# The WKV stage over four units, with a gap scan and sums taken on TensorE

### Which function is being tuned?

```python
x = x + _L0_xattn_ref(ctx_2048, ctx_2048, _layernorm(x, axis=-1), ...)      # long convolution
x = x + _L0_ffn_ref(_layernorm(x, axis=-1), ...)                             # 16 experts, weighted
x = x + _L1_xattn_ref(8, 128, 256, time_decay, time_first, _layernorm(x, axis=-1), ctx_2048)
x = x + _L1_ffn_ref(_layernorm(x, axis=-1), ...)                             # 32 experts, top 4

def _L1_xattn_ref(batch_size, seq_len, embedding_dim, time_decay, time_first, k, v):
    w, u = -exp(time_decay), time_first
    aa, bb, pp = 0, 0, -1e38                      # each [B=8, C=256]
    def step((aa, bb, pp), (kt, vt)):             # scanned over T=128
        ww = u + kt
        q = maximum(pp, ww)
        e1, e2 = exp(pp - q), exp(ww - q)
        y_t = (e1 * aa + e2 * vt) / (e1 * bb + e2)
        ww2 = pp + w
        q2 = maximum(ww2, kt)
        e1b, e2b = exp(ww2 - q2), exp(kt - q2)
        return (e1b * aa + e2b * vt, e1b * bb + e2b, q2), y_t
```

### Which lines change?

The stage is cut into four units (two halves of batches x two halves of channels), each 128 partitions x 512 columns. Instead of transposing the tokens, TensorE multiplies them with DIFF, a matrix with 1 on the diagonal and -1 beside it, which gives each key minus the key before it. A scan with min and add over these steps gives the gap between the running maximum and the key, from which all exponents follow; the old max scan, its decay table and the stage's tensor work on GpSimd go. The denominator and the numerator are each summed in a PSUM bank of their own by two fp32 products with the identity as weights, the second shifted by one column. ScalarE is given one table set by hand at the start, after its Sqrt, and takes Exp, Ln, Relu and Identity from then on. The refinement of the reciprocal is folded into three instructions. The result goes back through transposes in two halves, so that the first half's add and statistics precede the last two quotients. In the diff below the removed lines of the stage are left out, since the kernel before shows them.

```diff
@@ -39,8 +39,8 @@
 CWR = 3
 NT1 = E1
 NTOK = NB * P
-T1 = P + 1
-LOW = -1e38
+HIGH = 1e38
+TOP = 30.0
 UNUSED = 8192.0
 GR = 8
 RING = 4
@@ -91,6 +91,7 @@
         IDENT = sb("IDENT", [P, P])
         UPPER = sb("UPPER", [P, P])
         ONES = sb("ONES", [P, P])
+        DIFF = sb("DIFF", [P, P])
         IOTA = sb("IOTA", [P, P])
         VAL = sb("VAL", [P, K0, NB])
         IOTA1 = sb("IOTA1", [P, P])
@@ -101,6 +102,8 @@
         RES1 = sb("RES1", [P, NB * E1])
         RES8 = sb("RES8", [P, E1 * NB])
         DEC = sb("DEC", [P, KT])
+        LIFT = sb("LIFT", [P, KT])
+        TOPS = sb("TOPS", [P, 1])
         FIRST = sb("FIRST", [P, KT])
         STAT = sb("STAT", [P, NB, 6])
         MV = sb("MV", [P, NB, 2])
@@ -305,6 +308,9 @@
                         times_q(h // 2 - 2)
                 times_q(OFF - 1)
 
+                p_link(nc.gpsimd.affine_select(out=DIFF[:, :], in_=IDENT[:, :], compare_op=ALU.not_equal, fill=-1.0,
+                                               base=1, pattern=[[-1, P]], channel_multiplier=1))
+                p_link(nc.gpsimd.memset(TOPS[:, :], TOP))
                 p_link(nc.gpsimd.memset(UPPER[:, :], 1.0))
 
                 p_link(nc.gpsimd.affine_select(out=UPPER[:, :], in_=UPPER[:, :], compare_op=ALU.is_ge, fill=0.0,
@@ -329,8 +335,6 @@
                 features_out(act, a_tp, a_qt, XNT)
                 act.wait_ge(loaded_small, 96)
                 nc.scalar.activation(DEC[:, :], TD[:, :], ACT.Exp).then_inc(a_dec, 1)
-                act.wait_ge(a_dec, 1)
-                nc.scalar.mul(DEC[:, :], DEC[:, :], -1.0).then_inc(a_dec, 1)
                 for j in range(OFF):
                     act.wait_ge(a_conv, 4 * j + 4)
                     if j >= 2:
@@ -1483,22 +1487,32 @@
         ring_w1 = [sem(f"ring_up{i}") for i in range(WR // 2)]
         ring_w2 = [sem(f"ring_down{i}") for i in range(WR2 // 4)]
         zero_rows = sem("zero_rows")
...
+        c_std = sem("c_std"); c_var = sem("c_var"); c_xn = sem("c_xn"); c_tp = sem("c_tp"); c_step = sem("c_step")
+        c_pad = sem("c_pad"); c_lift = sem("c_lift"); c_gap = sem("c_gap"); c_relu = sem("c_relu")
+        c_exp = sem("c_exp"); c_den = sem("c_den"); c_ln = sem("c_ln"); c_guess = sem("c_guess")
+        c_y = sem("c_y"); c_over = sem("c_over"); c_bb = sem("c_bb"); c_ve = sem("c_ve"); c_num = sem("c_num"); c_back = sem("c_back"); c_added = sem("c_added"); c_zero = sem("c_zero")
+        UN = 2 * KT
         with ExitStack() as sc:
             def cb(name):
...
+                return sc.enter_context(nc.sbuf_tensor(name, [P, UN, NB // 2, P], F32))
+            STEP = cb("STEP"); GAP = cb("GAP"); BELOW = cb("BELOW"); E1B = cb("E1B"); E2B = cb("E2B"); EE = cb("EE")
+            BB = cb("BB"); VB = cb("VB"); AA = cb("AA"); VE = cb("VE"); TT = cb("TT"); GUESS = cb("GUESS")
+            YF = cb("YF")
             ZR = sc.enter_context(nc.sbuf_tensor("ZR", [P, 1024], F32))
             block = sc.enter_context(nc.Block())
+            def unit(a, u):
+                return a[:, u, :, :].rearrange("p b t -> p (b t)")
+            def den_bank(u):
+                return (4, 6, 0, 2)[u]
+            def values(u):
+                h, k = u // KT, u % KT
+                return CT[:, k, 4 * h:4 * h + 4, :]
             @block.sync
             def _(sp):
@@ -1515,116 +1529,168 @@
             @block.gpsimd
             def _(gp):
                 nc.gpsimd.memset(ZR[:, :], 0.0).then_inc(c_zero, 1)
...
+                nc.gpsimd.tensor_scalar(LIFT[:, :], FIRST[:, :], -1.0, TOP, ALU.mult, ALU.add).then_inc(c_lift, 1)
+                nc.gpsimd.memset(STEP[:, :, :, 0:1], HIGH).then_inc(c_pad, 1)
+                nc.gpsimd.memset(EE[:, :, :, 0:1], 1.0).then_inc(c_pad, 1)
                 gp.wait_ge(zero_rows, 16 * 8)
             @block.scalar
             def _(act):
                 act.wait_ge(c_var, 1)
                 nc.scalar.activation(STD[:, :], STD[:, :], ACT.Sqrt).then_inc(c_std, 1)
...
+                nc.scalar.preload_act_table_set("natural_log_exp_and_others")
+                def steps_out(u):
+                    act.wait_ge(c_tp, u + 1)
+                    nc.scalar.activation(STEP[:, u, :, 1:], PS[:, u, :].rearrange("p (b t) -> p b t", t=P)[:, :, 1:],
+                                         ACT.Identity, bias=DEC[:, u % KT:u % KT + 1]).then_inc(c_step, 1)
+                def factors(u):
+                    act.wait_ge(c_gap, u + 1)
+                    nc.scalar.activation(unit(BELOW, u), unit(GAP, u), ACT.Relu, scale=-1.0).then_inc(c_relu, 1)
+                    nc.scalar.activation(unit(E1B, u), unit(GAP, u), ACT.Relu).then_inc(c_relu, 1)
+                    act.wait_ge(c_relu, 3 * u + 2)
+                    nc.scalar.activation(unit(E2B, u), unit(BELOW, u), ACT.Exp, scale=-1.0).then_inc(c_exp, 1)
+                    nc.scalar.activation(unit(E1B, u), unit(E1B, u), ACT.Exp, scale=-1.0).then_inc(c_exp, 1)
+                    act.wait_ge(c_over, u + 1)
+                    if u == 0:
+                        act.wait_ge(c_lift, 1)
+                    nc.scalar.activation(EE[:, u, :, 1:], EE[:, u, :, 1:], ACT.Relu,
+                                         bias=LIFT[:, u % KT:u % KT + 1], scale=-1.0).then_inc(c_relu, 1)
+                    act.wait_ge(c_relu, 3 * u + 3)
+                    nc.scalar.activation(EE[:, u, :, 1:], EE[:, u, :, 1:], ACT.Exp, bias=TOPS[:, 0:1],
+                                         scale=-1.0).then_inc(c_exp, 1)
+                def reciprocal(u):
+                    act.wait_ge(c_den, u + 1)
+                    nc.scalar.activation(unit(GUESS, u), PS[:, den_bank(u), :], ACT.Ln).then_inc(c_ln, 1)
+                    act.wait_ge(c_ln, u + 1)
+                    nc.scalar.activation(unit(GUESS, u), unit(GUESS, u), ACT.Exp, scale=-1.0).then_inc(c_guess, 1)
+                for u in range(UN):
+                    steps_out(u)
+                factors(0)
+                for u in range(1, UN):
+                    factors(u)
+                    reciprocal(u - 1)
+                reciprocal(UN - 1)
             @block.vector
             def _(dve):
                 deviations(dve, 1e-5, c_std, c_var)
                 normalize(XN, c_xn)
...
+                dve.wait_ge(c_zero, 1)
+                dve.wait_ge(c_pad, 2)
+                def gaps(u):
+                    dve.wait_ge(c_step, u + 1)
+                    nc.vector.tensor_tensor_scan(unit(GAP, u), ZR[:, 0:4 * P], unit(STEP, u), 0.0,
+                                                 ALU.min, ALU.add).then_inc(c_gap, 1)
+                def excess(u):
+                    dve.wait_ge(c_relu, 3 * u + 1)
+                    nc.vector.tensor_tensor(EE[:, u, :, 1:], PS[:, u, :].rearrange("p (b t) -> p b t", t=P)[:, :, 1:],
+                                            BELOW[:, u, :, 0:P - 1], ALU.subtract).then_inc(c_over, 1)
+                def sums(u):
+                    dve.wait_ge(c_exp, 3 * u + 2)
+                    nc.vector.tensor_tensor_scan(unit(BB, u), unit(E1B, u), unit(E2B, u), 0.0,
+                                                 ALU.mult, ALU.add).then_inc(c_bb, 1)
+                    v_link(nc.vector.tensor_tensor(VB[:, u, :, :], E2B[:, u, :, :], values(u), ALU.mult))
+                    v_do(nc.vector.tensor_tensor_scan(unit(AA, u), unit(E1B, u), unit(VB, u), 0.0, ALU.mult, ALU.add))
+                    dve.wait_ge(c_exp, 3 * u + 3)
+                    v_link(nc.vector.tensor_tensor(VE[:, u, :, :], EE[:, u, :, :], values(u), ALU.mult))
+                    nc.vector.engine_nop().then_inc(c_ve, 1)
+                def quotient(u):
+                    dve.wait_ge(c_guess, u + 1)
+                    v_do(nc.vector.scalar_tensor_tensor(unit(TT, u), PS[:, den_bank(u), :], -1.0, unit(GUESS, u),
+                                                        ALU.mult, ALU.mult))
+                    dve.wait_ge(c_num, u + 1)
+                    v_do(nc.vector.tensor_tensor(unit(AA, u), PS[:, den_bank(u) + 1, :], unit(GUESS, u), ALU.mult))
+                    v_sync()
+                    nc.vector.scalar_tensor_tensor(unit(YF, u), unit(TT, u), 2.0, unit(AA, u),
+                                                   ALU.add, ALU.mult).then_inc(c_y, 1)
+                def add_pairs(h):
+                    for n in (2 * h, 2 * h + 1):
+                        dve.wait_ge(c_back, n + 1)
+                        nc.vector.tensor_tensor(X[:, 2 * n:2 * n + 2, :],
+                                                PS[:, 4 + n, :].rearrange("p (b c) -> p b c", b=2),
+                                                X[:, 2 * n:2 * n + 2, :], ALU.add).then_inc(c_added, 1)
+                    for n in (2 * h, 2 * h + 1):
+                        dve.wait_ge(c_added, n + 1)
+                        tile_statistics(2 * n)
+                        tile_statistics(2 * n + 1)
+                gaps(0)
+                gaps(1)
+                excess(0)
+                gaps(2)
+                gaps(3)
```

(59 more changed lines are left out.)

### Where does the old version spend its time?

How to read it: one execution, slowest core, us unless ns; L and a number is a source line. 1 busy time by engine, 2 the same in 40 slices (tenths; PEclk the granted TensorE clock), 3 DMA queues, 4 the chain that set the end, 5 groups by cost and what they waited for, 6 DMA issues and landing times. The chain is left out here.

```text
span 582.9 us, 7082 instructions
## 1 busy us (share of the span) xinstructions
PE 440.0 (75%) x2364; PEld 372.7 (64%) x2364; DVE 330.1 (57%) x534; ACT 236.0 (40%) x470; POOL 256.2 (44%) x225
## 2 busy tenths in 40 slices
PE   0899469999999999999951002099999997879830
PEld 0544259888888888888841002089999886679720
DVE  4799965444444444444377999828810174655406
ACT  1311064433333333333236550365354485766510
POOL 4399330033323232323213770434247267776536
PEclk9999969999999999999986555579999998997865
DMA  8700010184343333411019200020012067997565
GB/s 298 258 2 0 1 54 2 51 225 118 118 126 127 82 110 127 125 50 61 1 68 353 66 1 0 0 73 1 1 51 63 1 186 246 280 291 249 158 220 172
DMA packets 23582, 64.34 MB, mean 110 GB/s; under 512 B 3597, under 2 KB 10902, under 8 KB 22499
## 3 DMA queue, kind: packets, MB, share of 16 engines
q1 hardware_dynamic: 19611, 55.58, 29.7%
q0 software_dynamic: 3072, 8.12, 4.3%
q10 hardware_dynamic: 864, 0.19, 0.2%
HBM read 53.60 MB, written 10.55 MB: 110 GB/s over the span
## 5 line engine op out<-in xcount | busy, mean ns | idle before, releaser
L513 POOL TENSOR_TENSOR SGW<-SGF,CWB 128x512 f32<-128x512 f32 x44 | 60.2, 1367 | 147.8 <-ACT SGF L533 117.1
L677 PE MATMUL PS<-XHI,WHI 128*128 128x512 f32 x200 | 79.0, 395 | 1.2 <-DVE HF L581 0.8
L677 PE MATMUL PS<-XLO,WHI 128*128 128x512 f32 x200 | 78.6, 393 | 0.0
L677 PE MATMUL PS<-XHI,WLO 128*128 128x512 f32 x200 | 78.1, 390 | 0.0
L539 ACT ACTIVATE HHI<-HF 128x512 fp32r<-128x512 f32 x50 | 31.6, 632 | 110.7 <-DVE HF L581 69.3
L581 DVE TENSOR_TENSOR HF<-SGW,PS 128x512 f32<-128x512 f32 x44 | 30.3, 688 | 72.9 <-POOL SGW L513 72.9
L690 PE MATMUL PS<-WHI,HLO 128*128 128x256 f32 x200 | 56.6, 283 | 0.0
L690 PE MATMUL PS<-WLO,HHI 128*128 128x256 f32 x200 | 56.6, 283 | 0.0
L690 PE MATMUL PS<-WHI,HHI 128*128 128x256 f32 x200 | 56.5, 283 | 0.0
L174 PE MATMUL PS<-IDENT,XN 128*128 128x128 f32 x64 | 14.4, 417 | 51.6 <-DVEq L165 34.7
L588 DVE TENSOR_TENSOR HLO<-HF,HHI 128x512 fp32r<-128x512 f32 x50 | 34.6, 692 | 32.8 <-ACT HHI L539 32.1
(11 more groups left out here) (218 smaller groups left out, 1100.0 us busy)
## 6 DMA issues: line engine op xcount, KB each, us to landing
W<-in_w SPq DMA_DIRECT2D x24, 704.0 KB, 5.8
WRAW<-in_wall SPq DMA_DIRECT2D x25, 384.0 KB, 4.5
CWB<-cw_rows SPq DMA_DIRECT2D x8, 512.0 KB, 3.8
y_rows<-ZR SPq DMA_DIRECT2D x8, 512.0 KB, 5.4
TOEP<-in_toep SPq DMA_DIRECT2D x4, 512.0 KB, 11.1
CWB<-cw_rows SPq DMA_DIRECT2D x4, 448.0 KB, 3.7
CWB<-cw_rows SPq DMA_DIRECT2D x4, 384.0 KB, 3.8
SW<-in_sw SPq DMA_DIRECT2D x1, 1408.0 KB
```

The costliest lines, as they stand in the source:

```text
L513: nc.gpsimd.tensor_tensor(SGW[:, n % 2, :], SGF[:, n % 2, :], CWB[:, y % CWR, h * HT:(h + 1) * HT], ALU.mult).then_inc(f_weighted, 1)
L677: last = nc.tensor.matmul(PS[:, bank, :], w[:, n // 2 % WCH, at:at + P], a[:, k, tokens(n), :].rearrange("p b t -> p (b t)"), start=(m == ...
```

### How fast was the old version?

| | |
|---|---|
| measured time, median of 3 | 583.39 us (582.76 to 583.7) |
| the profiled execution's own time | 585.19 us |
| its span in the profile | 582.9 us |
| busy: PE, DVE, ACT, POOL | 440.0, 330.1, 236.0, 256.2 us |
| the WKV stage in the timeline | 301.73 us (first instruction) to 364.74 us (last statistics) |
| busy in the slice 315 to 330 us: PE, DVE, ACT, POOL | 0.00, 14.88, 10.72, 7.91 us |
| busy in the slice 330 to 350 us: PE, DVE, ACT, POOL | 0.00, 19.76, 8.91, 16.19 us |

### What was predicted before the run?

VectorE, at its uncontended rate, was taken to bound the WKV stage: 30.5 us of work, 6 us of waits, 2.8 us of adds and statistics, then 3.8 us more. With 15.5 us taken off, the forecast was 568.0 us, range 563.0 to 573.5.

### Did it help?

The kernel now needs 3.2% less time.

The kernel after takes 564.76 us (median of 4, 564.14 to 566.84) against 583.55 us (median of 4), a ratio of 0.968 with a 95% interval of 0.9645 to 0.9715: 18.8 us faster. The forecast was 568.0 us, in a range of 563.0 to 573.5.

The account below looks back on a forecast made before the run.

Parts of the forecast that it names:

- VectorE sets the pace, and GpSimd slows it; count it undisturbed.: WKV stage: VectorE counted at its uncontended rate, 7.6 us a unit, 30.5 us for four; a scan 2.31 us undisturbed, 4.16 beside GpSimd.
- VectorE waits some 6 us: 4 us for the first factors from ScalarE and 2 us for the sums.: WKV stage: VectorE waits some 4 us while ScalarE copies all four units out first, and 2 us for sums from PSUM.
- 30.5 + 6 + 2.8: First scan to last quotient: 30.5 us of VectorE, 6 us of waits, 2.8 us for the first half's adds and statistics.
- Laid out in order: WKV stage: first scan at 307.6 us, last quotient about 347 us, end near 350.7 instead of 364.7 us, 14 us sooner.
- the better end: WKV stage: 17 us sooner where the waits overlap better, against 14 us at the cautious end.
- the choice of 15.5 us: WKV stage: 15.5 us taken off, between the cautious 14 us and the better 17 us.
- The clock is at 0.50, so the products with DIFF take 1.7 us a unit.: Start of WKV stage: TensorE's clock at 0.50, DIFF products about 1.7 us a unit, first scan possible near 307.6 us.
- What follows just shifts.: Program behind the WKV stage: it only moves earlier, with no gain counted beyond the 15.5 us.
- A way to slower: Whole kernel: the chance of a slower result was put at 0.03.

### Why was the prediction right, and where it was off?

**The main cause of the measured 18.8 us.** VectorE sets the pace of the stage, and the change both stops GpSimd's reads beside it and leaves it less to do. In the kernel before VectorE was busy 48.8 us with 6 scans and 16 element-wise operations that take 33.4 us undisturbed (6 x 2.31 + 16 x 1.22), so some 15.4 us were lost beside 27.4 us of GpSimd work. In the kernel after, the stretch from the first scan to the last quotient keeps VectorE busy for 31.8 us, 2.7 us of it for adds and statistics that used to come later, so 29.1 us for the same task. Of the 19.7 us that VectorE is spared, some 15 us are thus the delay beside GpSimd, and some 4 us are less work. One operation of the kernel before shows the delay, first beside GpSimd and then without it:

```profile
343.96 3.03 POOL L1541 TENSOR_TENSOR E2B<-E2B,XN 128x1024 f32<-128x1024 f32 x1
345.00 3.08 DVE L1615 TENSOR_TENSOR KB<-KB,KX 128x1024 f32<-128x1024 f32 x1
346.96 3.33 POOL L1532 TENSOR_TENSOR KX<-XN,CT 128x1024 f32<-128x1024 f32 x1
...
353.92 1.22 DVE L1615 TENSOR_TENSOR KB<-KB,KX 128x1024 f32<-128x1024 f32 x1
```

Three runs show the cause. With eight GpSimd products of 128x1024 put beside the new stage, used by nothing, the kernel took 578.9 us and not 564.8 us. With 24.1 us of GpSimd memsets in their place, which read nothing, it took 563.5 us. With GpSimd's work of the old kernel moved to VectorE, eight operations more, it took 578.0 us and not 583.1 us.

**Where the 18.1 us of the stage lie.** The first scan starts 6.2 us into the stage and not 7.7 us (1.5 us). From there to the last quotient pass 35.3 us and not 49.4 us (14.0 us). Behind it come 3.9 us and not 6.4 us (2.6 us), as half of the adds and statistics are done by then.

**The path from 63.5 to 45.4 us of stage, step by step.** Moving GpSimd's eight operations to VectorE: 63.50 to 57.05 us, so 6.5 us. The gap scan over four units with one table, but with the denominator and the numerator added up by VectorE: 50.24 us, 6.8 us more. There VectorE and GpSimd together have 32 element-wise operations of 512 columns, where the old kernel had 24 of 1024: 8,192 columns fewer. This step is a bundle, and how much of it the finer units bring and how much the new arithmetic is not shown. The sums on TensorE: 45.39 us, 4.9 us more, for eight additions of 0.68 us, 5.4 us, taken off VectorE. No single step is the whole. Stopping the reads without the rewrite brought only about a third, 6.5 of 18.1 us, since eight operations of 1.2 us came onto VectorE with it; the shares hold for this order of steps only. The other way round, 24.0 us of GpSimd products put beside the new stage take back 12.7 us of it.

**"VectorE sets the pace, and GpSimd slows it; count it undisturbed."** Right. The forecast had 1.17 us for a scan (half of 2.31 us is 1.16), 0.68 us for an element-wise operation, and 30.5 us for the 36 operations (at these prices 30.4). Recorded were 1.22 and 0.67 to 0.69 us, but in an unbroken row the next operation starts some 0.1 us before the recorded end: a scan at 314.80 us and the next operation at 315.94, a quotient's first step at 322.77 and its second at 323.37. So VectorE was busy only 31.8 us in the stretch from the first scan to the last quotient, which also holds the first half's two adds and four statistics; the forecast had 33.3 us for the same. SBUF is the on-chip memory that holds the tiles, and PSUM is the one that TensorE writes. Which operations are slowed, and by what, is what the runs show: beside GpSimd products a scan of two tiles took 3.24 us and not 1.22 us, an operation of one PSUM and one SBUF input stayed at 0.66 us, and beside 24.1 us of GpSimd memsets the kernel took 563.5 us.

**"VectorE waits some 6 us: 4 us for the first factors from ScalarE and 2 us for the sums."** Too much: this is the term that was mis-sized most. VectorE was idle 3.6 us of that stretch of 35.3 us: 1.7 us for the first factors, 1.4 us ahead of the first half's way back, the rest in small pieces. One reason why the first factors came sooner is that TensorE's clock rose under the products with DIFF (told below), so that ScalarE had all four units copied out at 310.1 us; at 1.7 us a unit it would have been some 2 us later, an estimate from the start of the first copy at 306.18 us. A run in which these products took 5.95 us and not 5.28 us (the one with the sums on VectorE) stood idle there for 1.46 and 0.64 us and not for 1.08 and 0.64 us, which agrees.

No quotient waited for its sum. But the 1.4 us are the sums' doing. The transposes of the first half's result stand on TensorE behind the four products of the third unit's sums. These started only at 329.11 us, after 3.6 us of idling and at a granted clock of 0.50, and filled TensorE up to 335.27 us; the result to be transposed was ready at 331.0 us, and VectorE stood still until 335.90 us. At 0.86 us a product they would have been done near 332.6 us, before VectorE was free at 334.55 us (an estimate). They started late because they wait until VectorE has read the steps of all four units (its last such read started at 328.38 us), though the third unit's two banks held only those of the first two. No run tried the weaker wait.

The stretch was forecast at 39.3 us (30.5 + 6 + 2.8). With 2.4 us less waiting and 1.5 us less work it is 4 us shorter; the way back behind it took 3.4 us up to the last statistics and not 3.8 us. Laid out in order the forecast had 14.0 us off the stage, gave 17 us as the better end and took 15.5 us without a sum of its own; measured were 18.1 us, beyond that better end. So the choice of 15.5 us hid a part of the error of the layout, and the time came out 3.2 us below the forecast 568.0 us.

**"The clock is at 0.50, so the products with DIFF take 1.7 us a unit."** Right for the start only. The 1.7 us are an estimate: twice the 0.86 us between the two products of 512 columns in rows 2, where the granted clock was 1.00 (51.7 to 53.6 us). The granted clock was 0.50 from 301 to 305 us, 0.73 from 305 to 309 us and 0.91 from 309 to 315 us, after TensorE had been busy without a pause from 304.07 to 309.35 us. ScalarE could copy the first unit at 306.18 us, the second 1.4 us later and the others 0.9 us apart. The first scan started 6.2 us into the stage against 5.9 us forecast, and ScalarE had copied out the last unit 9.3 us into it. The sums on TensorE ran at both levels, 1.7 or 0.86 us a product. Both were short enough for the quotients, and the slower one cost the 1.4 us told above.

**"What follows just shifts."** Right within the scatter: 215.9 us behind the stage against 217.7 us, where kernels with the same code there gave 215.3 to 218.1 us.

**A way to slower would have been no overlap between the units, and table loads between Ln and Exp.** It did not come. Behind the one for its Sqrt, ScalarE had one load ahead of the stage's work, and the units overlapped so well that VectorE was busy 19.4 of the 19.7 us from 314.8 to 334.5 us. With the hand-set table taken out, nine loads of 1.28 us came in place of one, and the stage grew by 3.8 us to 49.2 us. In the kernel after no load stands between Ln and Exp: the one at 302.32 us, of the set natural_log_exp_and_others, is the last of the stage.

### What carries over to other kernels?

Before work is given to GpSimd beside a busy VectorE, look at what both read: where VectorE's operations have two SBUF tiles as inputs and GpSimd reads SBUF too, each delays the other (here a scan went from 1.22 to 3.24 us, a GpSimd addition from 1.26 to 2.17 us), and a helper with 27.4 us of work cost its neighbour some 15.4 us. An addition that VectorE has no time for may go to an idle TensorE as two accumulating products with the identity, if TensorE's slower clock is counted (0.50 here after 3.6 us of idling, 1.7 us a product and not 0.86 us) and nothing urgent queues behind them. Judge a stage by the one engine that has no gaps: count its columns at the undisturbed rate, and then look for what stretches its operations in the timeline.

### What did the runs show that was not expected?

- An addition of 128x508 on GpSimd instead of VectorE was worth nothing: stage 50.34 against 50.24 us. GpSimd was busy 12.2 us with eight of them, and VectorE, 42 operations in both, was busy 37.1 us against 31.8 us with the sums on TensorE.
- 24.1 us of memsets on GpSimd beside VectorE left the stage at 45.5 us, against 58.1 us with 24.0 us of products.
- A switch of ScalarE's table between two operations cost no more than its load: Ln ended at 330.12 us (329.52 + 0.60), the load ran from 330.13 to 331.41 us, and the Exp behind it started at 331.43 us. The run is the one without the hand-set table, and the load took 1.28 us.
- TensorE's clock in the first 30 us behind the stage does not follow from the sums in it: it was 0.68 in the kernel after and also with the sums on VectorE, 0.63 before, and 0.58 with the sums on TensorE and the products on GpSimd. What stays open is how far it shortens the next stage. At 0.68 the length behind the stage was 215.3 to 217.0 us, at 0.58 and 0.59 it was 216.0 to 218.1 us, and these ranges overlap.
